# Which engine fetches which rows: five single tiles a round instead of four, their indices kept in SBUF as 16-bit numbers

## The edit

ScalarE takes four tiles a round instead of three, at blocks 8, 13, 18 and 22; SyncE still takes one, but from the second round of a layer on (`first` holds the first round in each layer). All node numbers of the singles are loaded once, narrowed to 16 bits by VectorE, and kept in SBUF; the loads of them in every round, and their waits, are gone. A register load brings sixteen.

```diff
 SINGLES = (
-    Single(BY_ACT, 9, 3, (1, 1)),
-    Single(BY_ACT, 16, 3, (1, 1)),
+    Single(BY_ACT, 8, 3, (1, 1)),
+    Single(BY_ACT, 13, 3, (1, 1)),
+    Single(BY_ACT, 18, 3, (1, 1)),
     Single(BY_ACT, 22, 3, (1, 1)),
-    Single(BY_SP, 22, 2, (0, 0)),
+    Single(BY_SP, 22, 2, (1, 1)),
 )
...
-CHUNK = 8
+CHUNK = 16
...
-        single_idx = [sb(f"single_idx{q}", [1, P], I32) for q in range(len(SINGLES))]
+        single_idx = sb("single_idx", [len(SINGLES), SUPERS * P], I16)
+        single_idx_wide = wide[0:len(SINGLES), 2 * STEPS:2 * STEPS + SUPERS * P].bitcast(I32)
...
-        SPLIT_STEPS = 5
+        SPLIT_STEPS = 6
...
             def part(u, g, w):
                 chunks = [(q, c) for q in mine if q in w.active for c in range(0, P, CHUNK)]
                 for q, c in chunks[len(chunks) * g // NG:len(chunks) * (g + 1) // NG]:
-                    first = SINGLES[q].first
                     if c == 0:
-                        eng.wait_ge(s_single_idx[q], (u + (1 - first[0] + k * (SUPERS - first[1]))) * 16)
-                        eng.nop(nofuse=True)
                         wait(eng, m.messages, (u - 1) * SB + SINGLES[q].block + 1)
                         eng.nop(nofuse=True)
-                    eng.load(held, single_idx[q][:, c:c + CHUNK])
+                    eng.load(held, single_idx[q:q + 1, bass.ds(u * P + c, CHUNK)])
                     for r in range(CHUNK):
                         node = eng.snap(held[r], min_val=0, max_val=NBLK * BLOCK - 1)
                         place(q, c + r, node)
-                    if c + CHUNK == P:
-                        load_idx(u + 1, q)
...
                 def step(u, g, w):
...
                         for b in blocks_of(g):
                             for a in y_blocks_at(b):
                                 load_y(a)
+                        if g == NG - 1:
+                            sp.wait_ge(s_split, SPLIT_STEPS)
                     rows_part(u, g, w)
...
             sp.dma_start(dst_seq[:], dst_run).then_inc(s_dst_runs, 16)
+            sp.dma_start(single_idx_wide, src_single).then_inc(s_single_idx, 16)
...
+            def narrow_single_idx():
+                dve.wait_ge(s_single_idx, 16)
+                split_link(dve.tensor_copy(single_idx[:], single_idx_wide))
...
             split_partition()
             split_column()
+            narrow_single_idx()
```

More of the change, by code:

```diff
@@ L14 @@
 I32 = mybir.dt.int32
+I16 = mybir.dt.int16
 P = 128
@@ L204, in build @@
         s_junk = sem("junk_rows_cleared")
-        s_single_idx = [sem(f"single_idx_loaded{q}") for q in range(len(SINGLES))]
+        s_single_idx = sem("single_idx_loaded")
         s_root_stored = [sem(f"root_stored{s}") for s in range(2)]
@@ L365, in one_by_one @@
             held = [eng.alloc_register(f"{who}_row{k}_{r}") for r in range(CHUNK)]
[L367 to L376, removed]
             def part(u, g, w):
@@ L390, in part @@
                         place(q, c + r, node)
-                    if c + CHUNK == P:
-                        load_idx(u + 1, q)
-            return part, load_first_idx, last_idx_loaded
+            return part
         BLOCKS_OF = [cdiv(NBLK, 2), NBLK // 2]
@@ L446, in place_row @@
                     sp.dma_start(single[q][e:e + 1, :], y_table[bass.ds(node, 1), :]).then_inc(m.single_made[q], 16)
-                rows_part, load_first_idx, last_idx_loaded = one_by_one(sp, BY_SP, k, place_row)
+                rows_part = one_by_one(sp, BY_SP, k, place_row)
                 def load_group(u, g):
@@ L466, in step @@
                             load_group(0, h)
-                        if k == 0:
-                            load_first_idx()
                         wait_y_stored(sp, k)
@@ L478, in step @@
                                 load_y(a)
+                        if g == NG - 1:
+                            sp.wait_ge(s_split, SPLIT_STEPS)
                     rows_part(u, g, w)
-                return step, last_idx_loaded
+                return step
             def store_out(a, s, u):
@@ L492, in _ @@
             sp.dma_start(run_table[JUNK:JUNK + P], ones[:, 0:D]).then_inc(s_junk, 16)
-            over_edges(sp, 0, load_edges(0)[0])
+            over_edges(sp, 0, load_edges(0))
             load_node_weights(sp, 1)
@@ L501, in _ @@
             over_nodes(sp, store_node_rows)
-            step, last_idx_loaded = load_edges(1)
-            over_edges(sp, 1, step)
-            last_idx_loaded()
+            over_edges(sp, 1, load_edges(1))
             for s in range(2):
@@ L834, in place_column @@
                         ins.then_inc(m.single_made[q], 1)
-                columns_part, load_first_idx, last_idx_loaded = one_by_one(act, BY_ACT, k, place_column)
+                columns_part = one_by_one(act, BY_ACT, k, place_column)
                 def copy_y_t(a):
@@ L866, in step @@
                         store(u - 1, NG - 1)
-                return step, store, last_idx_loaded
+                return step, store
             def store_all_runs(k):
-                step, store, last_idx_loaded = store_runs(k)
+                step, store = store_runs(k)
                 over_edges(act, k, step)
                 store(SUPERS - 1, NG - 1)
-                if k == 1:
-                    last_idx_loaded()
             load_node_weights(act, 0)
@@ L1154 @@
     src_tiles = src_flat.reshape(P, SUPERS, TILES).transpose(1, 0, 2)
-    src_single = np.stack([src_tiles[[*range(SUPERS), s.first[1]], :, s.block * TPB + s.tile] for s in SINGLES], axis=1)
+    src_single = np.stack([src_tiles[:, :, s.block * TPB + s.tile].reshape(-1) for s in SINGLES])
     dst_run = np.full(P * steps + 2, N, dst.dtype)
```

## The program it belongs to

```
def _egnn_conv(x, src, dst, edge_attr, W_msg, W_edge, W_root, b):
    msg = x[src] @ W_msg + edge_attr @ W_edge
    agg = jax.ops.segment_max(msg, dst, num_segments=x.shape[0])
    agg = jnp.where(jnp.isneginf(agg), 0.0, agg)
    return agg + x @ W_root + b
c1 = leaky_relu(_egnn_conv(h, src, dst, edge_attr, W1_msg, W1_edge, W1_root, b1))   # h = relu(layernorm(x))
c2 = leaky_relu(_egnn_conv(c1, src, dst, edge_attr, W2_msg, W2_edge, W2_root, b2))
return x + c2
```

## Where the time went without the edit

| | us |
|---|---|
| median of 3 runs (4200.07 to 4203.47) | 4201.57 |
| the profiled execution's own time | 4197.54 |
| its span in the profile | 4195.7 |
| GpSimd (POOL) busy | 3057.5, 73% of the span |
| TensorE (PE) busy | 2267.3, 54% |
| ScalarE (ACT) busy | 1591.8, 38% |
| VectorE (DVE) busy | 1587.2, 38% |

### One profiled run, no edit

The page is one execution under the profiler, slowest core; times in us unless marked ns, Lnnn a source line. Parts: engine busy times, 40 slices in busy tenths (PEclk is TensorE's granted clock), DMA queues, the critical chain, the costliest instruction groups (busy, mean ns, idle before and its releaser), DMA issues. The chain is left out here.

```text
span 4195.7 us, 75009 instructions
## 1 busy us (share of the span) xinstructions
PE 2267.3 (54%) x6066; PEld 1100.9 (26%) x6066; DVE 1587.2 (38%) x4251; ACT 1591.8 (38%) x12491; POOL 3057.5 (73%) x3223
## 2 busy tenths in 40 slices
PE   6555656565555555555754565555555555555530
PEld 5223323232222222222732222222222222222210
DVE  7466777775422222222421222222222222222224
ACT  3144444434444444443322444444444444444310
POOL 5577777777777777776765777777777777777766
PEclk8677677777565665655775657665666666566655
DMA  4333333333333333332333333333333233333333
GB/s 145 94 99 99 99 89 99 99 97 92 98 96 92 95 99 99 89 99 90 106 108 92 98 96 93 99 99 92 98 99 98 89 99 99 97 91 99 96 90 106
DMA packets 229518, 410.54 MB, mean 98 GB/s; under 512 B 99771, under 2 KB 129782, under 8 KB 229014
## 3 DMA queue, kind: packets, MB, share of 16 engines
q0 software_dynamic: 102464, 157.59, 15.6%
q10 hardware_dynamic: 33208, 158.80, 9.7%
q1 hardware_dynamic: 93342, 89.91, 7.3%
HBM read 232.59 MB, written 173.44 MB: 97 GB/s over the span
## 5 line engine op out<-in xcount | busy, mean ns | idle before, releaser
L525 POOL DMA_INDIRECT rows<-y_table,idx x2998 | 2838.4, 947 | 1009.8 <-issue 899.7
L832 ACT ACTIVATE single<-wide 96x1 f32 x12288 | 1457.9, 199 | 2036.2 <-issue 1785.5
L681 PE MATMUL pair_a<-rows,ident 128*128 128x384 f32 (+1 forms) x1496 | 1030.9, 786 | 1594.3 <-DMA rows<-y_table,idx 1593.6
L976 DVE SCALAR_TENSOR_TENSOR run_rows<-run_rows,mask,pair_a 128x96 f32<-128x96 f32 x2992 | 938.8, 314 | 2357.3 <-PE pair_a L681 1956.6
L699 PE MATMUL pair_a<-w_edge,ea_sb 128*128 128x384 f32 x1496 | 984.2, 755 | 46.5 <-DMA ea_sb<-edge_attr_t 42.3
L681 PEld LDWEIGHTS pair_a<-rows,ident 128*128 128x128 f32 x1496 | 326.0, 268 | 2314.7 <-DMA rows<-y_table,idx 2305.2
L699 PEld LDWEIGHTS pair_a<-w_edge,ea_sb 128*128 128x128 f32 x1496 | 405.2, 291 | 289.3 <-issue 213.8
L954 DVE TENSOR_TENSOR hot_p<-ps_iota,dst_p 128x512 bf16<-128x512 f32 x391 | 267.8, 685 | 19.9 <-issue 19.7
L525 POOL DMA_INDIRECT agg<-run_table,end_row x200 | 195.9, 980 | 63.4 <-issue 60.4
L954 DVE TENSOR_TENSOR hot_c<-ps_iota,dst_c 128x400 bf16<-128x400 f32 x391 | 220.6, 564 | 0.0
L720 PE MATMUL ps_count<-hot_c,hot_p 128*128 128x100 bf16 x1564 | 153.3, 251 | 54.2 <-DVE hot_c L954 52.9
(11 more groups left out here) (113 smaller groups left out, 663.3 us busy)
## 6 DMA issues: line engine op xcount, KB each, us to landing
run_table<-run_rows ACTq DMA_DIRECT2D x170, 768.0 KB, 3.6
single<-y_table SPq DMA_DIRECT2D x4352, 0.4 KB
rows<-y_table,idx POOLq DMA_INDIRECT x2998, 2.4
ea_sb<-edge_attr_t SPq DMA_DIRECT2D x170, 256.0 KB
run_table<-run_rows ACTq DMA_DIRECT2D x34, 576.0 KB, 2.9
agg<-y_table SPq DMA_DIRECT2D x50, 192.0 KB, 2.6
ea_sb<-edge_attr_t SPq DMA_DIRECT2D x34, 192.0 KB
y_table<-y_sb SPq DMA_DIRECT2D x25, 192.0 KB, 1.9
```

What stands on the lines that cost most here:

```text
L525: return pool.indirect_dma_start(out=dst, out_offset=None, in_=table, in_offset=bass.IndirectOffsetOnAxis(ap=index, axis=0))
L681: mm = pe.matmul(out[:, t * D:(t + n) * D], ident[:], rows[s][:, t:t + n, :].rearrange("p t d -> p (t d)"), start=False, stop=t == runs[-1 ...
L832: ins = act.activation(single[q][:, e:e + 1], y_t[:, bass.ds(node, 1)], ACT.Copy)
L976: dve.scalar_tensor_tensor(out=run_rows[r][:, slot, :], in0=last, scalar=mask[:, bass.ds(n * TPB + j, 1)], in1=ps_msg[msg_bank(b)][:, j * ...
```

## Measured

Run time went up by 53.6%.

The changed kernel takes 6456.61 us (median of four runs, 6452.37 to 6457.67) against 4201.59 us before: the ratio is 1.5365, 95% interval 1.5338 to 1.5391. It is slower by 2255 us, where 112.6 us less were forecast.

What follows compares the result with a forecast made beforehand. GpSimd was taken to bound both edge passes, with ScalarE and SyncE keeping up: 4201.6 less 37.6 us for fewer gathers and 75 us for index waits gives 4089 us, range 4070 to 4117.

Steps and rivals of the forecast that it cites:

- the price of the register load: ScalarE's load of sixteen costs 0.48 us like eight, at most twice; 76 to 91 us of a 109 us round.
- 30 gathers fewer: GpSimd, two layers: tiles left to ScalarE and SyncE rise from 65 to 80 a layer; 1.25 us each, 37.6 us.
- waits for indices at the start of a layer: GpSimd's waits for tile indices, 42.3 + 36.7 = 79 us over two layers, of which some 75 us come back.
- SyncE's single rows in a layer's first round: SyncE's queue: 24 single-row transfers take 13.03 us ahead of the next index load; without them it lands before GpSimd asks.
- The strongest way to slower: ScalarE: a 16-bit load of sixteen costs 2.5 us, a round 140 us, about 5100 us in all; slower: 0.04.

## Afterwards

### Why the prediction was wrong

The main cause: reading node numbers of 16 bits from SBUF into registers takes ScalarE 3378 ns for sixteen, where eight of 32 bits took 545 ns before and sixteen of 32 bits take 1024 ns. With the numbers kept as 32 bits, and all else of the change left in, the kernel took 4082.95 us instead of 6456.61 us, against 4201.59 us before the change.

**The step that failed is the price of the register load.** The prediction took the gap of 0.48 us between two bunches of eight column copies, allowed up to twice that for sixteen values, and concluded that ScalarE needs 76 to 91 us of a round of 109 us and keeps up. For sixteen 32-bit values that allowance was right: the load took 1024 ns. For 16-bit values it was not. A chunk is 3.38 + 1.78 = 5.16 us, 32 chunks are 165 us a round, and the round was measured at 183.3 us, where GpSimd's 88 gathers before had set it at 110 us. The 18 us beside the chunks (below) are a second term, which the prediction put at nothing. The trace before had no 16-bit load in it; the width of the element was a new thing in the diff, and the prediction priced only the number of elements.

**It is the type, not the count, the address or the partition.** Four sizes, ScalarE's median load:

| | 8 values | 16 values | each further value | kernel |
|---|---|---|---|---|
| 32 bits | 548 ns | 1024 ns | (1024 - 548) / 8 = 60 ns | 4094.75 and 4082.95 us |
| 16 bits | 1717 ns | 3378 ns | (3378 - 1717) / 8 = 208 ns | 6607.78 and 6456.61 us |

All four keep the address from a register and the rows in several partitions. A value of 16 bits costs 3.5 times one of 32, although it is half the bytes. Why it does, no run here shows. The Trainium skill, on the page "Runtime: NRT & Kernel Launch", section "Instruction fetch mechanics", gives some 200 ns a register for a register load, in bulk too, speaking of the register loads that the runtime adds. The 208 ns here agree with that for 16-bit values read from SBUF; the 60 ns of 32-bit values do not.

**Why GpSimd could not hide it.** ScalarE runs beside GpSimd and was idle for part of every round, so a dearer load costs nothing until ScalarE's round is longer than GpSimd's. With the slow loads on SyncE alone (eight a round, 3.43 us each) the kernel took 4084.68 us; with them on ScalarE alone (32 a round), 6436.83 us. Beyond that point everything waits: TensorE 567 + 289 = 856 us of 1500 us of layer two for ScalarE's columns, GpSimd 297 us for row buffers that TensorE had not given back and 308 us for indices whose load waits for finished blocks.

**The gains that were predicted came with 32 bits.** The forecast was 37.6 us from 30 gathers fewer and 75 us from waits for indices at the start of a layer, 4089 us in all. With 32-bit numbers and sixteen a load the kernel took 4082.95 us, with eight 4094.75 us. In the first of them GpSimd's waits for indices fell from 93.3 to 17.0 us over the run, 76 us; the span fell by 4195.7 - 4082.9 = 112.8 us, which leaves 36.5 us, near what was forecast for the gathers. That is a remainder: no run took away the gathers alone or the single rows alone. SyncE's single rows in a layer's first round did stand ahead of the index loads, as predicted: without them the next load left 54 us after the first gather of layer two instead of 68 us, and the 13 us of waiting that are left there are the layer's own first load.

**The other side was named, but under-priced.** The strongest way to slower was a load of 2.5 us that makes ScalarE the longest, at about 5100 us, with a chance of 0.04. The mechanism was that one. The load was 3.38 us, and the round was 18 us longer than the loads and copies alone. The trace of one round (5097 to 5281 us) shows where most of them are: five loads right behind a store took 4.45 to 5.34 us, 7 us more together than the others, and at the end of the loop's body nothing ran on ScalarE for 4.1 us behind a branch. The remaining 7 us are the issue of six stores and small gaps. Two of the loads behind a store, from the chain in that round (start us, us):

```profile
5114.24 4.70 ACTq L376
5142.29 4.63 ACTq L376
```

### What to carry to other kernels

In these runs a register load is paid by the value, and the value's width is part of its price: keep numbers that an engine reads into registers at 32 bits unless a load of the narrow type has been seen in a trace. When a diff changes a type, a count and an address in one instruction, price each by a row, and where no row has it, widen the range to where the next engine becomes the longest: here ScalarE's 32 loads had room for (109 - 32 x 1.78) / 32 = 1.6 us each at most, and for (109 - 32 x 1.78 - 18) / 32 = 1.1 us once the 18 us are counted that its round spends beside loads and copies. The 1.02 us of sixteen 32-bit values fit with little to spare. A gain at one place (fewer gathers, earlier index loads) shows only while the engine that takes over the work still ends its round first.

### What the runs showed of the hardware

- A register load from SBUF: about 60 ns a value for 32-bit values (548 ns for eight, 1024 ns for sixteen) and 208 ns a value for 16-bit values (1717 and 3378 ns), on ScalarE. SyncE showed nearly the same: 692 and 1143 ns (56 ns a further value) against 1821 and 3430 ns (201 ns).
- One load of sixteen instead of two of eight saves little in the loads themselves: on ScalarE 2 x 548 - 1024 = 72 ns and 2 x 1717 - 3378 = 56 ns, on SyncE 2 x 692 - 1143 = 241 ns and 2 x 1821 - 3430 = 212 ns.
- A register address for the load shows as one operation of 52 ns ahead of it.
- A register load right behind a store in ScalarE's queue took longer: 4.45 to 5.34 us against 3.38 us, five times in one round of the changed kernel.
